# Two dense layers with experts on one core: each DRAM array laid out in the order in which it is transferred

## The chip, the cores and the metric

The kernel runs on one core of one Trainium2 chip. The metric is the time of one execution on the device in microseconds (us). The kernel before was run three times: the median is 110.33 us, the lowest 109.61 and the highest 110.71.

## The reference

x has the shape (2, 1024, 256): two sequences of 1024 tokens with 256 features. A sequence b picks one of 8 experts by `e = idx[b]`. All arrays are float32.

```
h  = gelu(x @ W1 + b1)                         # W1 256 x 1024
y  = concat(h @ W2 + b2, h @ We[e] + be[e])    # W2 1024 x 192, We[e] 1024 x 64
x1 = x + y
out = x1 + (x1 @ L1[e].T + l1b[e])             # L1[e] 256 x 256
```

## The kernel before

Everything is computed transposed: features lie on the 128 partitions, tokens along the row. The 2048 tokens form NT = 4 tiles of TOK = 512, a feature index splits into KI = 2 blocks of 128 rows, and the 1024 hidden features into NJ = 8 blocks. A step s stands for one tile and one hidden block, 32 steps in all. Each operand is split into a high part (fp32r) and a low part (the rest), and each product is the sum of three matmuls: high by high, low by high, high by low.

Each engine has its own program, written out by hand, and semaphores tie them together.

- TensorE warms up on a dummy tile, then runs `product_a(s)` (six matmuls of W1 with x, into `a_ps`), and three steps later (LAG = 3) `product_b` of the same step (six matmuls of W2 and the expert's columns with h, into `y_ps`). `product_c` (L1, into `z_ps`) follows each tile. The first `product_a` needs `w1_hi` of piece 0, `x_hi[0][0]` in two halves, and then `x_hi[0][1]` and `x_lo`. The first `product_b` needs `v_hi` and `v_lo` of piece 0, whose last 64 columns come from the expert's array `ex_raw`.
- ScalarE makes the high parts (`split_x_hi`, `split_w1_hi`, `split_v_hi`) and runs GELU twice a step. VectorE makes the low parts, and the residual sums.
- SyncE (SP) issues all of the large transfers from one queue, in this order: W1 piece 0 (128 KB), the two halves of x(0,0) (128 KB each), x(0,1) (256 KB), W1 pieces 1 and 2 (128, 256 KB), W2 piece 0 (192 KB), W1 piece 3 (256 KB). Then it waits for the expert indices, and issues the weights of expert 0 (512 KB), its biases (2 KB), W2 piece 1 (192 KB), W1 piece 4 (256 KB), W2 piece 2 (384 KB), x(1,0), x(1,1) (256 KB each), the second expert's weights, and the other four blocks of x. After that it waits for each output block (`o_ready`) and stores it. The last tile is stored in four blocks of 128 partitions by 256 tokens.

The layouts in DRAM before are as follows. Each partition's row of a transfer is contiguous; the pitch is the distance from one partition's row to the next.

| array | shape | row of a transfer | pitch |
|---|---|---|---|
| xT | (NT, P, KI, TOK) | 2 KB (halves 1 KB) | 4 KB |
| w1 | (P, NJ, KI, P) | 1 or 2 KB | 8 KB |
| w2 | (P, NJ, 192) | 1.5 or 3 KB | 6 KB |
| expert_w[e] | (P, 1024) | 4 KB | 4 KB |
| out | (NT, P, KI, TOK) | 2 KB (last tile 1 KB) | 4 KB |

Of the kernel before, what the change touches and what calls it, by code (L numbers as in the profile page):

```python
# [21 lines left out]
F32 = mybir.dt.float32  # L22
# [5 lines left out]
P = 128  # L28
TOK = 512
# [5 lines left out]
HALF = TOK // 2  # L35


def two_layer_kernel(nc, xT, idx, w1, b1, w2, expert_w, expert_b, out):


    NT, _, KI, _ = xT.shape
    _, NJ, _, _ = w1.shape
    B = idx.shape[1]
    E = expert_w.shape[0]
    SH = w2.shape[2]
    D = KI * P
    PART = D - SH
    OC = D // P
    TPB = NT // B
    STEPS = NT * NJ  # L50

    W1_PIECES = [(0, 1), (1, 2), (2, 4), (4, 6), (6, NJ)]
    V_PIECES = [(0, 2), (2, 4), (4, NJ)]

    def piece_of(pieces, j):
        return next(n for n, (lo, hi) in enumerate(pieces) if lo <= j < hi)

    with ExitStack() as ctx:
        def sb(name, shape, dt=F32):
            return ctx.enter_context(nc.sbuf_tensor(name, shape, dt))  # L60

        def sem(name):
            return ctx.enter_context(nc.semaphore(name))

        x_raw = sb("x_raw", [P, NT, KI, TOK])
        x_hi = sb("x_hi", [P, NT, KI, TOK], F32R)
        x_lo = sb("x_lo", [P, NT, KI, TOK], F32R)
        w1_raw = sb("w1_raw", [P, NJ, KI, P])
        w1_hi = sb("w1_hi", [P, NJ, KI, P], F32R)
        w1_lo = sb("w1_lo", [P, NJ, KI, P], F32R)  # L70
        w2_raw = sb("w2_raw", [P, NJ, SH])
        ex_raw = sb("ex_raw", [P, B, NJ * PART + KI * D])
# [10 lines left out]
        o_sb = sb("o_sb", [P, 2, OC, TOK])  # L83
# [11 lines left out]
        def columns(t):  # L95


            return [slice(0, TOK)] if t < NT - 1 else [slice(0, TOK // 2), slice(TOK // 2, TOK)]
# [13 lines left out]
        def out_count(t, c, n):  # L112

            return OC * t + n * OC + c + 1

        idx_in = sem("idx_in")
        b1_in = sem("b1_in")
        w1_in = [sem(f"w1_in{n}") for n in range(len(W1_PIECES))]
        x_in = [[sem(f"x_in{t}_{k}") for k in range(KI)] for t in range(NT)]
        x_first_in = sem("x_first_in")  # L120
        w2_in = [sem(f"w2_in{n}") for n in range(len(V_PIECES))]
        ex_in = [sem(f"ex_in{b}") for b in range(B)]
# [22 lines left out]
        stored = [sem(f"stored{n}") for n in range(2)]  # L145
# [3 lines left out]
        @block.sync  # L149
        def _(sp):  # L150
            def load_w1(n):
                lo, hi = W1_PIECES[n]
                sp.dma_start(w1_raw[:, lo:hi], w1[:, lo:hi]).then_inc(w1_in[n], 16)  # L153

            def load_w2(n):
                lo, hi = V_PIECES[n]
                sp.dma_start(w2_raw[:, lo:hi], w2[:, lo:hi]).then_inc(w2_in[n], 16)  # L157

            def load_x(t, k):
                sp.dma_start(x_raw[:, t, k], xT[t, :, k]).then_inc(x_in[t][k], 16)  # L160


            load_w1(0)
            sp.dma_start(x_raw[:, 0, 0, 0:HALF], xT[0, :, 0, 0:HALF]).then_inc(x_first_in, 16)
            sp.dma_start(x_raw[:, 0, 0, HALF:TOK], xT[0, :, 0, HALF:TOK]).then_inc(x_in[0][0], 16)
            load_x(0, 1)
            load_w1(1)
            load_w1(2)
            load_w2(0)
            load_w1(3)  # L170

            sp.wait_ge(idx_in, 16)

            def expert_of(b):
                return sp.value_load(idx_sb[0:1, b:b + 1], min_val=0, max_val=E - 1)  # L175

            def load_expert(b):
                e = bass.ds(expert_of(b), 1)
                sp.dma_start(ex_raw[:, b], expert_w[e].rearrange("e p n -> p (e n)")).then_inc(ex_in[b], 16)
                sp.dma_start(eb_col[:, b], expert_b[e].rearrange("e p n -> p (e n)")).then_inc(eb_in[b], 16)  # L180

            load_expert(0)
            load_w2(1)
            load_w1(4)
            load_w2(2)
            for t in range(1, NT):
                for k in range(KI):
                    load_x(t, k)
                if t < B:
                    load_expert(t)  # L190
            for t in range(NT):
                for n, cols in enumerate(columns(t)):
                    for c in range(OC):
                        sp.wait_ge(o_ready, out_count(t, c, n))
                        sp.dma_start(out[t, :, c, cols], o_sb[:, t % 2, c, cols]).then_inc(stored[t % 2], 16)
            for n in range(2):
                sp.wait_ge(stored[n], 16 * OC * sum(len(columns(t)) for t in range(n, NT, 2)))

        def w2_of(n):
            lo, hi = V_PIECES[n]  # L200
            return w2_raw[:, lo:hi]

        def we_of(b, n):
            lo, hi = V_PIECES[n]
            return ex_raw[:, b, 0:NJ * PART].rearrange("p (j c) -> p j c", j=NJ)[:, lo:hi]
# [10 lines left out]
        def _(act):  # L216
            def split_x_hi(t, k):
                act.wait_ge(x_in[t][k], 16)
                nc.scalar.activation(x_hi[:, t, k], x_raw[:, t, k], ACT.Copy).then_inc(x_hi_ready[t][k], 1)

            def split_w1_hi(n):
                lo, hi = W1_PIECES[n]
                act.wait_ge(w1_in[n], 16)
                nc.scalar.activation(w1_hi[:, lo:hi], w1_raw[:, lo:hi], ACT.Copy).then_inc(w1_hi_ready, 1)

            def split_v_hi(b, n):
                lo, hi = V_PIECES[n]
                act.wait_ge(w2_in[n], 16)
                nc.scalar.activation(v_hi[:, b, lo:hi, 0:SH], w2_of(n), ACT.Copy).then_inc(v_hi_ready, 1)
                act.wait_ge(ex_in[b], 16)  # L230
                nc.scalar.activation(v_hi[:, b, lo:hi, SH:D], we_of(b, n), ACT.Copy).then_inc(v_hi_ready, 1)

# [32 lines left out]
            def split_ahead(s):  # L265
# [12 lines left out]
                if j == 5 and t < NT - 1:  # L278
                    for k in range(KI):
                        split_x_hi(t + 1, k)  # L280
                if t == TPB - 1 and j < len(V_PIECES):
                    split_v_hi(1, j)
# [13 lines left out]
        def _(dve):  # L296
# [5 lines left out]
            def split_w1_lo(n):  # L302
                lo, hi = W1_PIECES[n]
                if n == 0:
                    dve.wait_ge(w1_first_ready, 1)
                else:
                    dve.wait_ge(w1_hi_ready, n)
                nc.vector.tensor_tensor(w1_lo[:, lo:hi], w1_raw[:, lo:hi], w1_hi[:, lo:hi].bitcast(F32),
                                        ALU.subtract).then_inc(w1_lo_ready, 1)

            def split_v_lo(b, n):
                lo, hi = V_PIECES[n]
                dve.wait_ge(v_hi_ready, 2 * (b * len(V_PIECES) + n) + 1)
                nc.vector.tensor_tensor(v_lo[:, b, lo:hi, 0:SH], w2_of(n),
                                        v_hi[:, b, lo:hi, 0:SH].bitcast(F32), ALU.subtract).then_inc(v_lo_ready, 1)
                dve.wait_ge(v_hi_ready, 2 * (b * len(V_PIECES) + n) + 2)
# [46 lines left out]
            nc.vector.memset(warm_act[:], 0.0).then_inc(warm_set, 1)  # L363
            lo, hi = W1_PIECES[0]
            dve.wait_ge(w1_in[0], 16)
# [47 lines left out]
        def _(pe):  # L413
# [4 lines left out]
            def product_a(s):  # L418

                t, j = divmod(s, NJ)  # L420
                if s >= A_BANKS:
                    pe.wait_ge(gelu_done, s - A_BANKS + 1)
                n = piece_of(W1_PIECES, j)
                bank = a_ps[s % A_BANKS]
# [128 lines left out]
```

## Time and profile before

| what | us |
|---|---|
| median of three runs | 110.33 |
| lowest and highest | 109.61, 110.71 |
| the profiled execution, its own time | 110.29 |
| its span (first to last instruction) | 108.4 |
| TensorE busy | 102.5 |
| ScalarE busy | 58.2 |
| VectorE busy | 53.6 |
| mean granted TensorE clock | 1.0 (full) |

The span lies inside the execution's own time; 1.9 us of the profiled execution lie around it. Busy time of matmuls is an upper figure, since they are pipelined. Data transfers run beside the engines. Each partition's row of a transfer shows in the trace as a packet, and each transfer adds 16 small ones that report its end.

### The profile page before, as it was taken

How to read it: one execution, taken by the hardware profiler on the slowest of the kernel's cores; microseconds unless marked ns; L12 is line 12 of the kernel's file. 1: busy time of each engine (PE TensorE's matmuls, PEld its weight loads, DVE VectorE, ACT ScalarE, POOL GpSimd, SP SyncE). 2: the span in 40 equal slices, each digit the busy share in tenths (PEclk: the TensorE clock that was granted, in tenths of full speed). 3: DMA queues.
4: the chain of work that ended last, by engine and by line, in shares of the span. 5: the costliest groups of instructions: out<-in, count | busy, mean ns of one | idle time of the engine just before them, and what ended most of it. 6: DMA issues, size and time to landing. Idle time of an engine off the chain costs nothing.

```text
span 108.4 us, 1289 instructions
## 1 busy us (share of the span) xinstructions
PE 102.5 (95%) x474; PEld 84.6 (78%) x474; DVE 53.6 (49%) x93; ACT 58.2 (54%) x102; POOL 1.4 (1%) x6
## 2 busy tenths in 40 slices
PE   6789899999999999999999999999999999999970
PEld 6558588888888888888888888888888888888860
DVE  0457587832569840672239320672239320273880
ACT  5167899964669623844449413844449413441410
POOL 5000000000000000000000000000000000000000
PEclk9999999999999999999999999999999999999999
DMA  2899995000000000004000000004000000005005
GB/s 62 260 234 309 357 401 217 6 0 0 0 0 0 3 3 0 0 34 166 0 0 0 0 0 0 0 21 178 0 0 0 0 0 0 0 5 188 6 7 187
DMA packets 4534, 7.17 MB, mean 66 GB/s; under 512 B 816, under 2 KB 2096, under 8 KB 4528
## 3 DMA queue, kind: packets, MB, share of 16 engines
q1 hardware_dynamic: 4464, 7.08, 19.2%
q8 instruction: 4, 0.07, 0.3%
q0 software_dynamic: 64, 0.00, 0.1%
q14 instruction: 2, 0.02, 0.1%
HBM read 4.99 MB, written 2.10 MB: 65 GB/s over the span
## 4 chain that ended last, share of the span: by engine, by line
PE 85%; DMA 5%; SPq 4%; DVE 1%; issue 1%; DVEq 0%; ACT 0%
PE y_ps L469 14%; PE y_ps L471 13%; PE y_ps L470 13%; PE a_ps L448 12%; PE a_ps L454 12%; PE a_ps L451 12%; DMA ex_raw<-expert_w 5%; PE z_ps L491 3%; PE z_ps L492 3%; PE z_ps L496 3%; SPq L153 2%; DVE o_sb L358 1%; SPq L175 1%; SPq L157 0%; SPq L160 0%
## 5 line engine op out<-in xcount | busy, mean ns | idle before, releaser
L328 DVE TENSOR_TENSOR h_lo<-h_full,h_hi 128x512 fp32r<-128x512 f32 x32 | 22.1, 691 | 40.5 <-ACT h_full L243 40.3
L242 ACT ACTIVATE h_hi<-a_ps,b_col 128x512 fp32r<-128x512 f32 x32 | 22.1, 692 | 35.3 <-PE a_ps L454 35.3
L469 PE MATMUL y_ps<-h_hi,v_lo 128*128 128x512 f32 x64 | 25.0, 390 | 0.4 <-DVE v_lo L317 0.4
L471 PE MATMUL y_ps<-h_lo,v_hi 128*128 128x512 f32 x64 | 24.9, 389 | 0.0
L470 PE MATMUL y_ps<-h_hi,v_hi 128*128 128x512 f32 x64 | 24.9, 389 | 0.0
L454 PE MATMUL a_ps<-x_hi,w_lo 128*128 128x512 f32 x62 | 24.1, 389 | 0.0
L451 PE MATMUL a_ps<-x_lo,w_hi 128*128 128x512 f32 x62 | 24.1, 389 | 0.0
L448 PE MATMUL a_ps<-x_hi,w_hi 128*128 128x512 f32 x62 | 24.1, 389 | 0.0
L243 ACT ACTIVATE h_full<-a_ps,b_col 128x512 f32<-128x512 f32 x32 | 22.0, 688 | 0.0
L469 PEld LDWEIGHTS y_ps<-h_hi,v_lo 128*128 128x128 f32 x64 | 12.0, 188 | 3.2 <-issue 0.8
L471 PEld LDWEIGHTS y_ps<-h_lo,v_hi 128*128 128x128 f32 x64 | 12.0, 188 | 2.5
L470 PEld LDWEIGHTS y_ps<-h_hi,v_hi 128*128 128x128 f32 x64 | 12.0, 188 | 2.5
L451 PEld LDWEIGHTS a_ps<-x_lo,w_hi 128*128 128x128 f32 x62 | 11.6, 188 | 2.5
L454 PEld LDWEIGHTS a_ps<-x_hi,w_lo 128*128 128x128 f32 x62 | 11.6, 188 | 2.4
L448 PEld LDWEIGHTS a_ps<-x_hi,w_hi 128*128 128x128 f32 x62 | 11.6, 188 | 2.4
L341 DVE SCALAR_TENSOR_TENSOR x_full<-y_ps,eb_col,x_raw 128x512 f32<-128x512 f32 (+1 forms) x10 | 6.0, 643 | 5.2 <-PE y_ps L471 5.2
L251 ACT ACTIVATE x_hi<-x_full 128x512 fp32r<-128x512 f32 (+1 forms) x10 | 5.3, 547 | 4.4 <-DVE x_full L341 4.3
L299 DVE TENSOR_TENSOR x_lo<-x_raw,x_hi 128x512 fp32r<-128x512 f32 x8 | 5.2, 687 | 1.2 <-ACT x_hi L258 0.7
L492 PE MATMUL z_ps<-x_hi,l_hi 128*128 128x512 f32 (+1 forms) x16 | 5.7, 362 | 0.0
L491 PE MATMUL z_ps<-x_hi,l_lo 128*128 128x512 f32 (+1 forms) x16 | 5.7, 362 | 0.0
L347 DVE TENSOR_TENSOR x_lo<-x_full,x_hi 128x512 fp32r<-128x512 f32 (+1 forms) x10 | 5.5, 582 | 0.3
L358 DVE SCALAR_TENSOR_TENSOR o_sb<-z_ps,eb_col,x_full 128x512 f32<-128x512 f32 (+1 forms) x8 | 5.1, 678 | 0.3 <-PE z_ps L496 0.3
(45 smaller groups left out, 57.7 us busy)
## 6 DMA issues: line engine op xcount, KB each, us to landing
x_raw<-xT SPq DMA_DIRECT2D x7, 256.0 KB, 6.3
out<-o_sb SPq DMA_DIRECT2D x6, 256.0 KB, 2.1
ex_raw<-expert_w SPq DMA_DIRECT2D x2, 512.0 KB, 6.1
w_raw<-w SPq DMA_DIRECT2D x3, 256.0 KB, 5.4
out<-o_sb SPq DMA_DIRECT2D x4, 128.0 KB, 1.8
w_raw<-w SPq DMA_DIRECT2D x2, 192.0 KB, 4.9
w_raw<-w SPq DMA_DIRECT2D x1, 384.0 KB, 6.3
w_raw<-w SPq DMA_DIRECT2D x2, 128.0 KB, 2.9
```

Of the source, the lines that this page charges most:

```text
L242: nc.scalar.activation(h_hi[:, s % H_SLOTS], a_ps[s % A_BANKS][:], ACT.Gelu, bias=b1_col[:, j:j + 1])
L243: nc.scalar.activation(h_full[:, s % H_SLOTS], a_ps[s % A_BANKS][:], ACT.Gelu, bias=b1_col[:, j:j + 1]).then_inc(gelu_done, 1)
L328: nc.vector.tensor_tensor(h_lo[:, n], h_full[:, n], h_hi[:, n].bitcast(F32), ALU.subtract).then_inc(h_ready, 1)
L358: nc.vector.scalar_tensor_tensor(o_sb[:, t % 2, c, cols], z_bank(c, n)[:, cols], eb_col[:, b, OC + c:OC + c + 1], x1_full[:, t % 2, c, col ...
L448: nc.tensor.matmul(bank[:], w1_hi[:, j, k], x_hi[:, t, k], start=(k == 0), stop=False)
L451: nc.tensor.matmul(bank[:], w1_hi[:, j, k], x_lo[:, t, k], start=False, stop=False)
L454: last = nc.tensor.matmul(bank[:], w1_lo[:, j, k], x_hi[:, t, k], start=False, stop=(k == KI - 1))
L469: nc.tensor.matmul(y_ps[c][:], v_lo[:, b, j, out_cols], h_hi[:, n], start=(j == 0), stop=False)
L470: nc.tensor.matmul(y_ps[c][:], v_hi[:, b, j, out_cols], h_hi[:, n], start=False, stop=False)
L471: last = nc.tensor.matmul(y_ps[c][:], v_hi[:, b, j, out_cols], h_lo[:, n], start=False, stop=(j == NJ - 1))
L491: nc.tensor.matmul(z, l1_lo[:, b, k, out_cols], hi, start=(k == 0), stop=False)
L492: nc.tensor.matmul(z, l1_hi[:, b, k, out_cols], hi, start=False, stop=False)
```

## The change

The host packs xT, w1 and w2 so that the rows of each single transfer stand right behind one another: the pitch becomes the row's own length. The transfers, their sizes, their order, their destinations and their semaphores stay. The output becomes (NT, KI, P, TOK): a store of a full tile's block writes 256 KB without a gap, and each 1 KB row of the last tile's stores has a pitch of 2 KB in place of 4 KB. The expert's array is laid out as before. The destination of the weight loads is written as a view with one dimension per partition. The core of the diff:

```diff
+W1_PIECES = [(0, 1), (1, 2), (2, 4), (4, 6), (6, 8)]
+V_PIECES = [(0, 2), (2, 4), (4, 8)]
+def x_pieces(NT, KI):
+    return [(0, 0, 0, HALF), (0, 0, HALF, TOK)] + [(t, k, 0, TOK) for t in range(NT) for k in range(KI) if t + k > 0]
...
+    def stretch(a, first, length):
+
+        return a[first * P:(first + length) * P].rearrange("(p n) -> p n", p=P)
...
             def load_w1(n):
                 lo, hi = W1_PIECES[n]
-                sp.dma_start(w1_raw[:, lo:hi], w1[:, lo:hi]).then_inc(w1_in[n], 16)
+                sp.dma_start(w1_raw[:, lo:hi].rearrange("p j k c -> p (j k c)"),
+                             stretch(w1, lo * KI * P, (hi - lo) * KI * P)).then_inc(w1_in[n], 16)
 
             def load_w2(n):
                 lo, hi = V_PIECES[n]
-                sp.dma_start(w2_raw[:, lo:hi], w2[:, lo:hi]).then_inc(w2_in[n], 16)
+                sp.dma_start(w2_raw[:, lo:hi].rearrange("p j c -> p (j c)"),
+                             stretch(w2, lo * SH, (hi - lo) * SH)).then_inc(w2_in[n], 16)
 
             def load_x(t, k):
-                sp.dma_start(x_raw[:, t, k], xT[t, :, k]).then_inc(x_in[t][k], 16)
+                sp.dma_start(x_raw[:, t, k], stretch(xT, (t * KI + k) * TOK, TOK)).then_inc(x_in[t][k], 16)
...
-            sp.dma_start(x_raw[:, 0, 0, 0:HALF], xT[0, :, 0, 0:HALF]).then_inc(x_first_in, 16)
-            sp.dma_start(x_raw[:, 0, 0, HALF:TOK], xT[0, :, 0, HALF:TOK]).then_inc(x_in[0][0], 16)
+            sp.dma_start(x_raw[:, 0, 0, 0:HALF], stretch(xT, 0, HALF)).then_inc(x_first_in, 16)
+            sp.dma_start(x_raw[:, 0, 0, HALF:TOK], stretch(xT, HALF, HALF)).then_inc(x_in[0][0], 16)
...
-                        sp.dma_start(out[t, :, c, cols], o_sb[:, t % 2, c, cols]).then_inc(stored[t % 2], 16)
+                        sp.dma_start(out[t, c, :, cols], o_sb[:, t % 2, c, cols]).then_inc(stored[t % 2], 16)
...
     xT = x.reshape(NT, TOK, KI, P).transpose(0, 3, 2, 1)
+    xT = np.concatenate([xT[t, :, k, lo:hi].ravel() for t, k, lo, hi in x_pieces(NT, KI)])
     w1 = W1.reshape(KI, P, NJ, P).transpose(1, 2, 0, 3)
+    w1 = np.concatenate([w1[:, lo:hi].ravel() for lo, hi in W1_PIECES])
     w2 = W2.reshape(NJ, P, D - PART).transpose(1, 0, 2)
+    w2 = np.concatenate([w2[:, lo:hi].ravel() for lo, hi in V_PIECES])
...
-    out = nc.dram_tensor("out", (NT, P, KI, TOK), F32, kind="ExternalOutput").ap()
+    out = nc.dram_tensor("out", (NT, KI, P, TOK), F32, kind="ExternalOutput").ap()
```

## Rows read from the trace of the kernel before

**Rows 1.** The page: busy time, and the 40 slices of 2.7 us.

```profile
PE 102.5 (95%) x474; PEld 84.6 (78%) x474; DVE 53.6 (49%) x93; ACT 58.2 (54%) x102; POOL 1.4 (1%) x6
...
PE   6789899999999999999999999999999999999970
...
DMA  2899995000000000004000000004000000005005
```

**Rows 2.** The chain that ended last: start us, length us, what.

```profile
5.45 5.85 DMA ex_raw<-expert_w
...
12.57 0.23 PE y_ps L470
...
105.55 0.39 DVE o_sb L358
```

**Rows 3.** TensorE and ScalarE in order of time, 4 to 13 us; brackets are idle.

```profile
4.81 0.47 PE L430 MATMUL a_ps<-x_hi,w_hi 128*128 128x512 f32 x1 [0.64 <-ACT x_hi L258]
...
6.33 0.50 PE L435 MATMUL a_ps<-x_hi,w_hi 128*128 128x512 f32 x1 [0.39 <-ACT x_hi L219]
...
7.39 0.63 ACT L224 ACTIVATE w_hi<-w_raw 128x512 fp32r<-128x512 f32 x1 [0.81 <-DMA w_raw<-w]
...
11.32 0.31 ACT L231 ACTIVATE v_hi<-ex_raw 128x128 fp32r<-128x128 f32 x1 [0.84 <-DMA ex_raw<-expert_w]
...
12.10 0.47 PE L469 MATMUL y_ps<-h_hi,v_lo 128*128 128x512 f32 x1 [0.43 <-DVE v_lo L317]
```

**Rows 4.** Busy time by engine, 12.1 to 103.9 us: length, PE, PEld, DVE, ACT, POOL, clock, DMA share, GB/s.

```profile
12.10:103.90 91.80, 91.80 (x413) 76.32 (x414) 46.30 (x76) 51.72 (x91) 0.00 (x0) 1.00 0.11 43
```

**Rows 5.** Issues on SP's queue in order of time, 1 to 6 us.

```profile
1.19 0.43 SPq L164 DMA_DIRECT2D x_raw<-xT  x1
1.66 0.42 SPq L165 DMA_DIRECT2D x_raw<-xT  x1
2.13 0.43 SPq L160 DMA_DIRECT2D x_raw<-xT  x1
...
5.45 0.35 SPq L179 DMA_DIRECT2D ex_raw<-expert_w  x1
```

**Rows 6.** Transfers issued in the first 5 us: count, size, median us from issue to landing.

```profile
x_raw<-xT SPq DMA_DIRECT2D x2, 128.0 KB, 2.5
x_raw<-xT SPq DMA_DIRECT2D x1, 256.0 KB, 3.5
```

**Rows 7.** DMA share and GB/s (last two columns) of stretches.

```profile
0.00:8.30 8.30, 6.23 (x40) 4.92 (x41) 3.00 (x9) 3.75 (x7) 1.42 (x6) 1.00 0.66 184
...
0.00:10.80 10.80, 8.73 (x51) 6.99 (x52) 4.85 (x12) 5.67 (x10) 1.42 (x6) 1.00 0.73 216
...
0.00:12.80 12.80, 10.31 (x57) 8.01 (x58) 5.60 (x13) 7.15 (x14) 1.42 (x6) 1.00 0.77 235
...
1.80:8.30 6.50, 5.43 (x35) 4.12 (x33) 2.88 (x7) 2.69 (x7) 0.68 (x2) 1.00 0.84 235
7.80:8.30 0.50, 0.50 (x3) 0.39 (x3) 0.24 (x1) 0.50 (x2) 0.00 (x0) 1.00 0.60 143
10.80:11.30 0.50, 0.50 (x4) 0.38 (x3) 0.46 (x1) 0.00 (x0) 0.00 (x0) 1.00 0.96 285
12.80:13.30 0.50, 0.50 (x3) 0.40 (x3) 0.48 (x1) 0.50 (x2) 0.00 (x0) 1.00 1.05 408
```

**Rows 8.** Packets of the stretch 1.8 to 2.3 us.

```profile
DMA packets 77, 0.08 MB, mean 156 GB/s; under 512 B 1, under 2 KB 77, under 8 KB 77
...
q1 hardware_dynamic: 77, 0.08, 60.1%
```

**Rows 9.** The page: SP's queue over the whole span, and the stores.

```profile
q1 hardware_dynamic: 4464, 7.08, 19.2%
...
out<-o_sb SPq DMA_DIRECT2D x6, 256.0 KB, 2.1
...
out<-o_sb SPq DMA_DIRECT2D x4, 128.0 KB, 1.8
```

More of the change, by code:

```diff
@@ L35 @@
 HALF = TOK // 2
+W1_PIECES = [(0, 1), (1, 2), (2, 4), (4, 6), (6, 8)]
+V_PIECES = [(0, 2), (2, 4), (4, 8)]
+def x_pieces(NT, KI):
+    return [(0, 0, 0, HALF), (0, 0, HALF, TOK)] + [(t, k, 0, TOK) for t in range(NT) for k in range(KI) if t + k > 0]
 def two_layer_kernel(nc, xT, idx, w1, b1, w2, expert_w, expert_b, out):
-    NT, _, KI, _ = xT.shape
-    _, NJ, _, _ = w1.shape
+    NT, KI, _, _ = out.shape
+    NJ = b1.shape[1]
     B = idx.shape[1]
     E = expert_w.shape[0]
-    SH = w2.shape[2]
+    SH = w2.shape[0] // (NJ * P)
     D = KI * P
@@ L50, in two_layer_kernel @@
     STEPS = NT * NJ
-    W1_PIECES = [(0, 1), (1, 2), (2, 4), (4, 6), (6, NJ)]
-    V_PIECES = [(0, 2), (2, 4), (4, NJ)]
+    def stretch(a, first, length):
+        return a[first * P:(first + length) * P].rearrange("(p n) -> p n", p=P)
     def piece_of(pieces, j):
@@ L551 @@
     got = np.asarray(r.results[0]["out"])
-    return np.ascontiguousarray(got.transpose(0, 3, 2, 1)).reshape(B, N, D)
+    return np.ascontiguousarray(got.transpose(0, 3, 1, 2)).reshape(B, N, D)
```

## The prediction, written before the change was run

> **What bounds the kernel now.** I read the busy times and the slices first. TensorE is busy for 102.5 of 108.4 us, and its digit is below 9 only in the first six slices and the last two; the DMA engines are loaded in the first seven slices, and after that only now and then [rows 1]. A change of layouts touches transfers alone, so the question is where a transfer ends a wait of TensorE. From 12.10 us to 103.9 us there is no such place: TensorE is busy for all 91.80 us, at full clock, with the DMA engines at a share of 0.11 [rows 4]. That stretch is 413 matmuls long whatever the arrays look like. What is left is a head of 12.1 us and a tail.
>
> The chain of waits tells which transfer ends the head: it runs over SP's issues and its wait for the indices to the expert's weights, issued at 5.45 us and landed 5.85 us later, then over one split on ScalarE and one on VectorE to the first `product_b` at 12.10 us [rows 2, 3]. The instructions in order of time show a second wait right behind it. TensorE stood idle for only 0.43 us ahead of that matmul [rows 3]; had the expert's weights been there at once, `product_b` would have begun at 12.10 - 0.43 = 11.67 us, when `product_a` of steps 0 to 3 is through. And that row of products hangs on x: the first matmul at 4.81 us waited for the split of x(0,0), whose second half landed at 4.2 us; the third, at 6.33 us, waited for the split of x(0,1), whose data came at 5.6 us [rows 3, 5, 6]. From 6.33 us on, the wait of ScalarE for W1 piece 2 (0.81 us, to 7.39 us) is the one that nearly shows: the split takes 0.63 us, and its matmuls come about 0.7 us behind it (third product at 8.8 us, by six matmuls a product at 0.23 us each [rows 2, 3]).
>
> So two chains race to the start of `product_b`: x(0,1), then four products (free at 11.67 us), and the expert's weights (12.10 us). The gain is 12.10 minus the later of the two.
>
> **What the transfers are limited by.** From 1.8 to 8.3 us they move 235 GB/s at a share of 0.84 [rows 7]. Two later stretches can be compared. Adding up the queue in its order, W1 piece 4 occupies the bytes from 2.23 to 2.49 MB, and x(1,0) and x(1,1) those from 2.89 to 3.41 MB. By the running means, 216 GB/s x 10.8 us = 2.33 MB were moved by 10.8 us and 235 x 12.8 = 3.01 MB by 12.8 us [rows 7] (up to 0.09 MB of them instructions). So at 10.8 to 11.3 us mostly W1 rows of 2 KB with a pitch of 8 KB are read, at 285 GB/s, and at 12.8 to 13.3 us x rows of 2 KB with a pitch of 4 KB, at 408 GB/s, both with the engines full (0.96 and 1.05) [rows 7]. Same row length, wider pitch, 30% slower. That is the one thing in this trace that speaks for the change. It is weak: the two stretches also differ in their neighbours (the 16-byte rows of the biases and 1.5 KB rows of W2 are close to the first).
>
> **The change, part by part.**
>
> - Packets. A packet is a partition's row before and after: SP's queue shows 4464 [rows 9], which is 31 transfers x (128 + 16) = 4464, the two fully contiguous expert reads included at 128 each. A contiguous source doesn't merge rows into larger packets there, so I count no change in number or size. What can change is how long a packet takes.
> - Issue on SP. The expert's contiguous read took 0.35 us to issue, the pitched ones 0.43 [rows 5]. The first came after a pause, the others back to back, so I take 0.43 for all: no change. The other bound is 0.08 us on each of the three issues ahead of x(0,1), 0.24 us on that chain.
> - The load pace. The lower bound of the gain is nothing, the upper is that all pitched rows move as x does at 12.8 us. I take a pace 10% better, a third of the difference between 285 and 408, because half of the early bytes are x, whose pitch of 4 KB is already the good case, and because the 1 KB rows of the first transfers took 0.601 x 16 x 500 / 77 = 62 ns each [rows 8] with engines that were idle for 40% of the time: there it is the issue every 0.47 us of 128 KB (279 GB/s) that limits, and the layout has no say.
> - Chain of x: W1 piece 0 and all of x tile 0 are 640 KB = 0.655 MB; at 235 GB/s 2.8 us. 10% of that is 0.28 us, so x(0,1) lands at 5.3 us and the four products end at 11.4 us.
> - Chain of the expert: 1472 KB = 1.51 MB stand ahead of it in the queue, 6.4 us at 235 GB/s; 10% is 0.64 us. Its own 512 KB keep their layout. `product_b` could start at 12.10 - 0.64 = 11.46 us.
> - The later one is 11.46 us, a gain of 0.64 us. ScalarE doesn't stand in the way: it waited 0.84 us for the expert's weights [rows 3], and its later work (W1 piece 4, W2 piece 2, GELU) follows that landing.
> - Loads of x tiles 1 to 3 and the second expert: needed from about 20 us on, landed by 18 us; nothing. If they came late the 91.80 us would show it.
> - Stores of tiles 0 to 2: TensorE is full beside them; nothing. The cover is `o_sb` with two slots, so a store may take a whole tile's 25 us in place of 2.1 to 2.5.
> - The last stores: the last one is issued after the last sum ends at 105.94 us and lands 1.8 us later; a 256 KB store takes 2.1 [rows 2, 9], so 128 KB more cost 0.3 us, and all but that is fixed. A tenth of 0.3 us is 0.03; both bounds, a third better or worse, are 0.1 us.
>
> The sum against the profiled execution: 110.29 - 0.64 - 0.03 = 109.6 us; that execution lies 0.04 us under the median. I forecast 109.7 us.
>
> The Trainium skill has a rule against a gain here, in "DMA: Bandwidth & Descriptors", section "Latency and other measured facts": in copies of rows with a large pitch, the rate falls only from pitches in the megabytes, and at 512 KiB it is still full. By it, pitches of 4 to 8 KB cost nothing, and the sum would be 110.3 us. This case's rows of W1 and x differ (285 against 408 GB/s) at pitches far below, so the trace doesn't plainly agree, and I keep the rule's outcome as rival A.
>
> **The rivals.**
>
> A. Nothing changes: the pitch has no part in the pace, and the early transfers are slow for another reason. For it: up to 8.3 us, where rows of x and of W1 both pass, the mean of 235 GB/s lies below that of either late stretch, so something beside the pitch limits there, and the contiguous expert read begins at 143 GB/s [rows 7]. Against it: 285 against 408. 110.3 us.
>
> B. The pitch is all of it: every row moves at 400 GB/s. Then x(0,1), issued at 2.13 us, lands after 2.5 us like the halves before it [rows 5, 6] and not after 3.5; the products end at 11.67 - 1.0 = 10.67 us. The 1.51 MB ahead of the expert take 3.8 us and not 6.4, so its weights are there more than 1.4 us sooner, and x sets the start: 12.10 - 10.67 = 1.43 us of gain, 108.9 us. Against it: in their first half microsecond the engines are busy for 0.60 of the time only [rows 8], for want of issued work, and no pitch explains that. The skill's "Advanced Engine Details and Errata", section on clock domains, puts an unobstructed 1 KiB descriptor at 42 to 43 ns, which, set against the 62 ns of the trace, would leave room for this case.
>
> C. Slower: without gaps the sixteen engines read the same few stretches of memory at the same time and get in one another's way. The place is the head, the sign for it the dip at 7.8 to 8.3 us, 143 GB/s at a share of 0.60, where the contiguous expert read starts [rows 7]. Taken half way, 190 GB/s: the 0.655 MB up to x(0,1) take 3.45 us for 2.8 (+0.65), the 1.51 MB ahead of the expert 7.9 for 6.4 (+1.5); `product_b` starts at 13.6 us and the time is 110.29 + 1.5 = 111.8 us. It decides from the point at which the pace of the first 1.5 MB falls below 235 GB/s. Against it: the dip is short. By the running means, 184 x 8.3 = 1.53 MB were moved by 8.3 us and 2.33 MB by 10.8 [rows 7], so the rest of the expert read and what followed it went at 0.81 MB / 2.5 us = 322 GB/s.
>
> **How the numbers follow.** Forecast (a gain of 0.2 to 1.0 us) 0.50; A 0.23; B 0.18; C 0.09. Three runs of the kernel before spread over 1.1 us, so about 1% (1.1 us: below 109.2 or above 111.4) is what a measurement tells from no change. Faster by over 1% is B and the far end of the forecast, 0.18 + 0.06 = 0.24. Slower by over 1% is most of C, 0.07. The rest, 0.69, is within 1%. The range goes from 108.7 us (B, with the 0.24 us of the issues) to 111.0 us (A with its scatter, and the mild part of C); it leaves out half of C and a little of B, about 0.1 in all.
>
> **What would show it.** In the profile after: landing of x(0,1) near 3.2 us for 3.5 (2.5 in B, 3.5 in A, over 4 in C); the expert's landing near 5.2 us for 5.85; the first `product_b` near 11.5 us; 1.8 to 8.3 us near 260 GB/s; a y_ps stretch still of 91.8 us; 4464 packets on SP's queue. The forecast is wrong if the packet count changes, if issue times move, or if another wait (W1 piece 2 on ScalarE) takes the place of x in the row of products.

## Result and profile after

The changed kernel takes 109.53 us (median of 22 runs, 109.27 to 111.32); the kernel before takes 110.74 us over 22 runs beside it. The ratio is 0.9908, with a 95% interval of 0.988 to 0.9937: 0.9% faster, about 1.0 us. Here and below, a ratio leaves out a kernel's runs that lie more than 1.5% above its fastest, six of the changed kernel's. Over all 22 runs the means are 110.02 and 110.62 us, 0.6 us apart. So 1.0 us is the upper figure of the gain and 0.6 us the lower one; what parts the runs comes back below.

The profiled execution took 109.72 us for 110.29 before, 0.57 us less, with a span of 107.9 us. I read it in the order of the prediction. First the page: busy time, the slices, SP's queue and the stores.

```profile
PE 102.4 (95%) x474; PEld 84.7 (79%) x474; DVE 53.5 (50%) x93; ACT 58.1 (54%) x102; POOL 1.4 (1%) x6
...
PE   6879999999999999999999999999999999999970
...
DMA  2899992000000000013000000014000000004005
...
q1 hardware_dynamic: 4464, 7.08, 18.6%
...
out<-o_sb SPq DMA_DIRECT2D x6, 256.0 KB, 2.1
...
out<-o_sb SPq DMA_DIRECT2D x4, 128.0 KB, 1.8
```

SP's queue still has 4464 packets and the last stores still take 1.8 us [rows 9]. The loads end a slice sooner: the seventh digit of the DMA row is 2 and was 5 [rows 1]. Next the stretches (last two columns: DMA share and GB/s).

```profile
0.00:9.60 9.60, 7.54 (x46) 6.06 (x47) 4.01 (x11) 5.38 (x10) 1.42 (x6) 1.00 0.73 231
0.00:10.40 10.40, 8.34 (x49) 6.72 (x50) 4.81 (x12) 5.67 (x10) 1.42 (x6) 1.00 0.76 239
1.80:8.30 6.50, 5.44 (x35) 4.22 (x33) 3.27 (x7) 3.03 (x8) 0.68 (x2) 1.00 0.89 288
9.80:10.30 0.50, 0.50 (x4) 0.42 (x3) 0.50 (x2) 0.08 (x1) 0.00 (x0) 1.00 0.98 321
12.80:13.30 0.50, 0.50 (x4) 0.41 (x3) 0.50 (x2) 0.50 (x3) 0.00 (x0) 1.00 1.01 410
11.56:103.36 91.80, 91.80 (x414) 76.32 (x414) 46.29 (x76) 51.69 (x91) 0.00 (x0) 1.00 0.11 41
```

The early pace rose from 235 to 288 GB/s [rows 7]. By the order of the queue the bytes of W1 piece 4 now pass between 9.6 and 10.4 us (2.22 and 2.49 MB by the running means), at 321 GB/s for 285. And the stretch from the first `product_b` on is the same 91.80 us of full TensorE, moved to an earlier start [rows 4]. The head in order of time:

```profile
3.92 0.42 ACT L270 ACTIVATE x_hi<-x_raw 128x256 fp32r<-128x256 f32 x1 [1.68 <-DMA x_raw<-xT]
...
4.48 0.64 PE L442 MATMUL a_ps<-x_hi,w_hi 128*128 128x512 f32 x1 [0.31 <-ACT x_hi L270]
...
5.67 0.63 ACT L231 ACTIVATE x_hi<-x_raw 128x512 fp32r<-128x512 f32 x1 [1.34 <-DMA x_raw<-xT]
...
6.36 0.50 PE L447 MATMUL a_ps<-x_hi,w_hi 128*128 128x512 f32 x1 [0.75 <-ACT x_hi L231]
...
10.78 0.31 ACT L243 ACTIVATE v_hi<-ex_raw 128x128 fp32r<-128x128 f32 x1 [0.89 <-DMA ex_raw<-expert_w]
...
11.31 0.39 PE L466 MATMUL a_ps<-x_hi,w_lo 128*128 128x512 f32 x1
...
11.56 0.47 PE L481 MATMUL y_ps<-h_hi,v_lo 128*128 128x512 f32 x1
```

The first matmul starts 0.33 us sooner than in [rows 3], but the third, which needs x(0,1), starts at 6.36 us, where it was 6.33. What had moved is the expert: its split starts at 10.78 us for 11.32, and `product_b` at 11.56 for 12.10 [rows 3], without idle time ahead of it. The gain of 0.54 us at that matmul is all but 0.03 of the 0.57 us of the execution. The chain that ended last runs over x(0,1) now and over the expert's weights no longer [rows 2]:

```profile
2.13 3.52 DMA x_raw<-xT
```

### The profile page after: what moved, and what is told of

Its sections match the earlier page's. It is cut to its first block, busy times and chain, and to the rows that moved or that the text cites. A ratio compares the mean times of both kernels' runs of the same rounds, so it can differ in the third digit from the quotient of the medians.

```text
span 107.9 us, 1289 instructions
## 1 busy us (share of the span) xinstructions
PE 102.4 (95%) x474; PEld 84.7 (79%) x474; DVE 53.5 (50%) x93; ACT 58.1 (54%) x102; POOL 1.4 (1%) x6
## 3 DMA queue, kind: packets, MB, share of 16 engines
q1 hardware_dynamic: 4464, 7.08, 18.6%
## 4 chain that ended last, share of the span: by engine, by line
PE 90%; DMA 3%; DVE 1%; SPq 1%; ACT 1%; DVEq 0%; issue 0%
PE y_ps L481 14%; PE y_ps L483 13%; PE y_ps L482 13%; PE a_ps L466 13%; PE a_ps L460 13%; PE a_ps L463 13%; DMA x_raw<-xT 3%; PE z_ps L503 3%; PE z_ps L504 3%; PE z_ps L508 3%; DVE o_sb L370 1%; ACT x_hi L231 1%; PE a_ps L447 0%; PE a_ps L450 0%; SPq L176 0%; SPq L177 0%
```

## The experiments

The kernels were timed in three groups (`inputs_only` to `x_only`, `fill_gaps` to `pitch_x4`, the last four), each group on one chip beside the kernel before, whose medians there were 110.88, 110.59 and 110.52 us. In all of them the computation is complete.

**Which arrays.** Three kernels take a part of the change, one takes the rest.

`inputs_only`, the change without its output layout:

```diff
-                        sp.dma_start(out[t, c, :, cols], ...)
+                        sp.dma_start(out[t, :, c, cols], ...)
```

> x, W1 and W2 are packed as in the change, the output stays as before. If the whole gain comes from the loads (theory), the ratio to the kernel before is about 0.991 and the first product_b starts near 11.6 us, with the expert's weights landing 5.3 us after issue. If the output layout has a part in it (rival), the ratio is nearer to 1, at 0.995 or above.

Measured: 109.54 us, ratio 0.9891 (0.9856 to 0.9927). The whole gain is there. Its profile is one in which TensorE ran at half pace in the head (below), so the start of `product_b` can't be compared; 1.8 to 8.3 us moved 293 GB/s, and the expert's weights landed after 4.7 us.

`output_only`, the kernel before with this one line and the output's shape changed:

```diff
-                        sp.dma_start(out[t, :, c, cols], ...)
+                        sp.dma_start(out[t, c, :, cols], ...)
```

> Only the output is laid out by tile and row block. Theory: ratio 0.999 to 1.001, first product_b at 12.1 us, last stores 1.8 us from issue to landing, because all stores but the last four lie beside a full TensorE. Rival: the last stores land sooner than 1.6 us and the ratio is 0.998 or less.

Measured: 110.33 us, ratio 0.9971 (0.9941 to 1.0001); `product_b` at 12.21 us, the last stores 1.8 us from issue to landing. The interval just reaches 1, and the last stores didn't move: no effect is shown, and one of up to 0.6% isn't excluded by the times. The profile has a warning in it. The loads are those of the kernel before, with 233 GB/s in 1.8 to 8.3 us, and yet the expert's weights landed after 5.3 us, as early as in the changed kernel. What held `product_b` back here was W1 piece 2, whose split began at 8.28 us for 7.39. So single landings scatter by half a microsecond between executions, and a landing in one profile is weak evidence.

`weights_only`, W1 and W2 packed, x and the output as before; `x_only`, x packed alone:

```diff
 # weights_only, against the changed kernel (the halves of x(0,0) and the output likewise)
-                sp.dma_start(x_raw[:, t, k], stretch(xT, (t * KI + k) * TOK, TOK))
+                sp.dma_start(x_raw[:, t, k], xT[t, :, k])
```

> Only W1 and W2 are packed (their pitches were the widest, 8 and 6 KB); x keeps its pitch of 4 KB. Theory: the pace of a row depends on its pitch, and x at 4 KB is already good, so this has nearly the whole gain: ratio 0.991 to 0.994, product_b by 11.7 us, 1.8 to 8.3 us at 270 GB/s or more. Rival (what counts is that a transfer reads one stretch, whatever it was): x's 640 of the first 1472 KB matter as much, and about half of the gain is seen, 0.995 to 0.997.

> Only x is packed. Theory: little, ratio 0.997 to 1.000, product_b at 11.9 to 12.1 us, 1.8 to 8.3 us near 240 GB/s. Rival: as for the weights, half of the gain, 0.995 to 0.997.

Measured: `weights_only` 110.55 us, ratio 0.9916 (0.987 to 0.9962); `x_only` 110.09 us, ratio 0.9958 (0.992 to 0.9996). The profiles tell them apart better than the ratios, whose intervals overlap. With the weights packed 1.8 to 8.3 us move 271 GB/s, the expert's weights land after 5.0 us and `product_b` starts at 11.36 us. With x packed it is 232 GB/s, 5.3 us and 11.59 us. So the early pace is the weights' doing, and `weights_only` is where the theory had it. The time is less clear. `x_only` missed the theory (a ratio of 0.997 or more, `product_b` at 11.9 us or later) and fell into the rival's range; the halves of x(0,0) landed after 2.4 and 2.3 us for 2.5. By the means of all 12 runs, 110.31 and 110.25 us, the two are alike. How the gain divides between weights and x isn't shown.

**TensorE at half pace in the head.** The median of `weights_only` lies above that of `x_only`, though its ratio is lower. The single runs say why: of the 12 runs of `weights_only`, five lie at 109.25 to 109.58 us and six at 110.67 to 111.36. The changed kernel has 14 runs at 109.27 to 109.72 and 8 at 110.66 to 111.32. The profile of `inputs_only` (110.86 us) shows a run of the upper group. TensorE in order of time:

```profile
4.47 0.77 PE L442 MATMUL a_ps<-x_hi,w_hi 128*128 128x512 f32 x1 [0.30 <-ACT x_hi L270]
...
6.24 0.79 PE L447 MATMUL a_ps<-x_hi,w_hi 128*128 128x512 f32 x1 [0.23 <-ACT x_hi L231]
...
8.11 0.63 PE L460 MATMUL a_ps<-x_hi,w_hi 128*128 128x512 f32 x1
8.53 0.63 PE L463 MATMUL a_ps<-x_lo,w_hi 128*128 128x512 f32 x1
8.96 0.63 PE L466 MATMUL a_ps<-x_hi,w_lo 128*128 128x512 f32 x1
9.39 0.45 PE L460 MATMUL a_ps<-x_hi,w_hi 128*128 128x512 f32 x1
...
9.91 0.40 PE L466 MATMUL a_ps<-x_hi,w_lo 128*128 128x512 f32 x1
10.14 0.39 PE L460 MATMUL a_ps<-x_hi,w_hi 128*128 128x512 f32 x1
10.37 0.39 PE L463 MATMUL a_ps<-x_lo,w_hi 128*128 128x512 f32 x1
...
12.89 0.39 PE L481 MATMUL y_ps<-h_hi,v_lo 128*128 128x512 f32 x1
```

To 9.4 us the matmuls start 0.43 us apart, after that 0.23 us: 512 columns in 0.43 us are 1.2 columns a nanosecond, which is TensorE's lower level (1.2 GHz); in 0.23 us they are 2.2, near its upper one (2.4 GHz). The column of the granted clock shows 1.00 for this stretch all the same:

```profile
6.00:9.00 3.00, 2.77 (x8) 2.19 (x8) 1.72 (x3) 1.71 (x5) 0.00 (x0) 1.00 0.92 328
10.00:13.00 3.00, 3.00 (x15) 2.46 (x14) 2.68 (x6) 3.00 (x9) 0.00 (x0) 1.00 1.02 375
```

`product_b` comes 1.33 us later than in the profile of the changed kernel, and this time data aren't late: the only waits for them are the 0.30 and 0.23 us in the rows above. The load on the DMA engines doesn't part the two levels either: it was 328 GB/s in the slow stretch and 375 in the fast one. To see whether idle time decides it, `fill_gaps` fills the head of the changed kernel with dummy matmuls:

```diff
-WARM = 28
+WARM = 31
...
                     nc.tensor.matmul(bank[:], w1_hi[:, 0, 0], x_lo[:, 0, 0], start=False, stop=False)
+                    warm_up(6)
                     pe.wait_ge(x_hi_ready[0][1], x_hi_parts(0, 1))
```

> The changed kernel with more dummy matmuls: 31 and not 28 ahead of the first product, and 6 in the wait for x(0,1). The runs of the changed kernel fall into two groups, near 109.4 and near 111.0 us, and the profile of inputs_only shows matmuls of the head at half pace. Theory: what parts the groups is whether TensorE is at full pace when the products begin, and idle time in the head decides that; then the group near 111 thins out (1 run in 10 or fewer, 8 of 22 before) and the lower group stays within 0.3 us of 109.4. Rival: the groups come from transfers that land later; then both groups stay, in the same shares.

Measured: 109.47 us, all 12 runs between 109.21 and 109.85 us, mean 109.50 for 110.02 of the changed kernel; ratio 0.9927 (0.9895 to 0.996). The upper group is gone and the lower one stayed where it was, so what TensorE does in the head decides it, and not the landings. Its own profile still has the first two product matmuls at half pace (to 5.8 us), and in other kernels with the same dummies a profile at half pace came back (below).

That it is the idle time isn't shown. The edit does two things, more work ahead of the first product and smaller gaps, and the profiles speak against a plain rule on gaps. Ahead of the first and the third product matmul TensorE stood idle for 0.30 and 0.23 us in `inputs_only`, which stayed at half pace to 9.4 us, and for 0.31 and 0.75 us in the changed kernel, which was at full pace by 6.4 us. `weights_only` was at full pace from its first product matmul, behind a longer gap:

```profile
5.07 0.47 PE L442 MATMUL a_ps<-x_hi,w_hi 128*128 128x512 f32 x1 [0.90 <-ACT x_hi L270]
```

**The dip at 3.4 to 4.2 us.** The changed kernel moves 96 GB/s there, and x(0,1) lands no sooner than before. The first suspect was the load of b1, 4 KB in rows of 32 bytes. `b1_late`:

```diff
+            pool.wait_ge(x_in[0][0], 16)
             pool.dma_start(b1_col[:], b1).then_inc(b1_in, 16)
```

> The changed kernel, but the load of b1 on GpSimd's queue (rows of 32 bytes) waits until the second half of x(0,0) has landed. In the changed kernel the transfers drop to 96 GB/s at 3.4 to 4.2 us, while packets of b1 take 17% of the engines. Theory: that small transfer holds up x(0,1); without it x(0,1) lands 3.0 us or less after its issue (3.5 in the changed kernel) and the lower group of runs goes to 109.0 us. Rival: the dip is a pause in the supply of packets on SP's queue; then x(0,1) still takes 3.4 to 3.5 us and nothing changes.

Measured: 109.99 us, ratio 1.0001 (0.9957 to 1.0044), the lowest run at 109.72. Three of the 12 runs lie in the upper group, and the lower one didn't go to 109.0 us. x(0,1) landed after 3.2 us, the stretch had 200 GB/s. But `fill_gaps`, with b1 where it was, had 196 GB/s and 2.9 us, so the dip is no mark of b1: it comes and goes between executions of the same transfers. What the edit cost (the lowest run is 0.45 us above that of the changed kernel) shows in the chain of waits of `b1_late`: b1 itself landed 3.92 us after its late issue, GELU waited for it, and the chain of `product_b` ran over it.

```profile
4.33 3.92 DMA b_col<-b
8.25 0.02 issue
8.27 0.69 ACT h_hi L255
8.96 0.59 ACT h_full L256
9.55 0.02 issue
9.57 0.69 DVE h_lo L341
...
11.68 0.47 PE y_ps L482
```

**Issue or pace.** `x01_on_act` takes x(0,1) out of SP's row of issues:

```diff
 # ScalarE's first instruction
+            act.dma_start(x_raw[:, 0, 1], stretch(xT, TOK, TOK)).then_inc(x_in[0][1], 16)
```

> The changed kernel, but x(0,1) is issued by ScalarE as its first instruction and not by SP as the fourth. Theory: x(0,1) is late because of its place in the issues, not because of the pace of its rows; then it lands by 4.7 us (5.65 in the changed kernel), the third matmul starts by 5.5 us, and the lower group of runs goes to 108.7 us or less. Rival: the early transfers are limited by pace; then the first half of x(0,0) lands as much later as x(0,1) lands sooner, and the time stays at 109.4 us.

Measured: 111.64 us, every run above 110, a mean of 111.79 us for 110.49 of the kernel before (ratio 1.0046, 0.9995 to 1.0098). Neither theory had so long a time. x(0,1), issued at 0.74 us, landed after 3.3 us, at 4.0 us and no longer at 5.65. The others came later: W1 piece 0 landed after 3.0 us for 2.1, and the second half of x(0,0) after 4.0 us for 2.2. This is the row of its split, and the first product behind it:

```profile
5.68 0.42 ACT L270 ACTIVATE x_hi<-x_raw 128x256 fp32r<-128x256 f32 x1 [3.02 <-DMA x_raw<-xT]
...
6.24 0.77 PE L442 MATMUL a_ps<-x_hi,w_hi 128*128 128x512 f32 x1 [2.07 <-ACT x_hi L270]
```

So transfers that are under way together share the engines: what one gains another loses, here the more urgent one. Pace isn't the only limit, though. To 4.2 us the transfers moved 147 GB/s here, for 111 in the changed kernel and 129 in `fill_gaps`, so the place in the row of issues has a part in it as well. And the products ran at half pace, behind 2.07 idle us.

**Adjoining rows, or the pitch?** The change does two things at once: rows adjoin, and the pitches of 4 to 8 KB are gone. `pitch_x4` goes the other way, with every pitch of x, W1 and W2 four times as wide as before:

```diff
+    w1 = np.concatenate([w1, np.zeros((P, 3 * NJ, KI, P), w1.dtype)], axis=1)
+    xT = np.concatenate([xT, np.zeros((NT, P, 3 * KI, TOK), xT.dtype)], axis=2)
+    w2 = np.concatenate([w2, np.zeros((P, 3 * NJ, D - PART), w2.dtype)], axis=1)
```

> The kernel before with every pitch of x, W1 and W2 four times as wide (16, 32 and 24 KB), the gaps filled with zeros that nobody reads. Theory: a row costs more the wider the pitch; then 1.8 to 8.3 us move at most 220 GB/s, the expert's weights land over 6.0 us after issue, and the ratio to the kernel before is 1.003 to 1.02. Rival: only whether rows adjoin matters; then it is the kernel before, 0.998 to 1.002.

Measured: 111.26 us, ratio 1.0032 (0.9983 to 1.0081), with 287 GB/s in 1.8 to 8.3 us and the expert's weights after 4.2 us. Neither theory had that: wide pitches, and a pace as good as packed. But 10 of 12 runs lay above 110.6 us, and the profile has TensorE at half pace to 10.3 us, so the layouts had to be compared with the head filled. Four kernels with the dummies of `fill_gaps`: `fill_before`, `fill_pitch_x4`, `fill_pitch_x2` (`1 *` in place of `3 *` above), and `fill_pad`, its loads packed but for 256 unused bytes behind each row, its output as before:

```diff
+    def stretch(a, n, first, length):
+        begin = (first + n * PAD) * P
+        return a[begin:begin + (length + PAD) * P].rearrange("(p n) -> p n", p=P)[:, 0:length]
```

> The kernel before with the dummy matmuls of fill_gaps, so that TensorE is at full pace in every run and the layouts can be compared without that. Theory: the layouts are worth what the landings say, about 0.6 us: median 110.0 us beside 109.47 of fill_gaps, all runs within 0.6 us, none above 110.6. Rival (the layout's gain was mostly fewer runs at half pace): median 109.6 us, no more than 0.2 us above fill_gaps.

> pitch_x4 with the dummy matmuls of fill_gaps. In pitch_x4 the loads moved at 287 GB/s in 1.8 to 8.3 us, as fast as packed ones, though the runs were slow with TensorE at half pace. Theory (the early pace suffers from the pitches of 4 to 8 KB and not from wider ones): 1.8 to 8.3 us at 275 GB/s or more, the time within 0.3 us of fill_gaps (109.5). Rival (a wider pitch costs more, and pitch_x4 looked fast only because TensorE ran at half pace beside it): below 250 GB/s and 110.2 us or more.

> The same with the pitches of x, W1 and W2 twice those of before (8, 16, 12 KB). If pace improves with the pitch beyond 8 KB, it lies between: 240 to 275 GB/s in 1.8 to 8.3 us, 109.6 to 110.0 us. If the pitch has no part in it, it is fill_before.

> Packed as in the change, but each partition's row of x, W1 and W2 is followed by 256 unused bytes, and the output is laid out as before. If what helps is that rows adjoin (the rule behind the change), the gain is gone: W1 piece 0 lands 2.4 us after its issue and the time is that of fill_before. If the pitches of 4 to 8 KB are what hurts, it stays: 2.0 to 2.1 us, 275 GB/s or more in 1.8 to 8.3 us, 109.5 us.

Measured, with `fill_gaps` of the group before (same chip) beside them (x(0,1) and expert: us from issue to landing in the profile; `product_b`: its start there):

| kernel | median us | all 12 runs | 1.8 to 8.3 us, GB/s | x(0,1) | expert | `product_b` |
|---|---|---|---|---|---|---|
| `fill_gaps` (packed) | 109.47 | 109.21 to 109.85 | 280 | 2.9 | 5.3 | 11.55 |
| `fill_pad` | 109.68 | 109.17 to 111.59 | 277 | 3.5 | 5.6 | 11.90 |
| `fill_before` | 110.09 | 109.42 to 111.43 | 232 | 3.3 | 5.7 | 12.00 |
| `fill_pitch_x4` | 110.30 | 109.53 to 111.95 | 282 | 4.0 | 4.8 | 13.25 |
| `fill_pitch_x2` | 111.46 | 110.21 to 114.36 | 244 | 4.1 | 5.2 | 12.18 |

The ratios to the kernel before are 0.9922 (0.9886 to 0.9959) for `fill_pad`, 0.9957 (0.9919 to 0.9995) for `fill_before`, 0.9969 (0.993 to 1.0008) for `fill_pitch_x4` and 1.0038 (0.999 to 1.0087) for `fill_pitch_x2`. The rows of the table's fourth column, in the order `fill_gaps`, `fill_before`, `fill_pad`, `fill_pitch_x2`, `fill_pitch_x4`:

```profile
1.80:8.30 6.50, 6.47 (x46) 5.29 (x44) 3.33 (x7) 3.21 (x8) 0.68 (x2) 1.00 0.95 280
```

```profile
1.80:8.30 6.50, 6.08 (x45) 4.91 (x43) 2.67 (x7) 2.48 (x7) 0.69 (x2) 1.00 0.77 232
```

```profile
1.80:8.30 6.50, 6.11 (x44) 4.88 (x42) 3.26 (x7) 3.06 (x8) 0.68 (x2) 1.00 0.94 277
```

```profile
1.80:8.30 6.50, 5.29 (x42) 4.24 (x40) 2.65 (x6) 1.83 (x6) 0.68 (x2) 1.00 0.86 244
```

```profile
1.80:8.30 6.50, 6.11 (x40) 4.95 (x38) 3.10 (x7) 2.41 (x6) 0.68 (x2) 1.00 0.91 282
```

The first `product_b` of `fill_gaps`, `fill_before` and `fill_pad`:

```profile
11.55 0.47 PE L482 MATMUL y_ps<-h_hi,v_lo 128*128 128x512 f32 x1 [0.16 <-DVE v_lo L329]
```

```profile
12.00 0.47 PE L470 MATMUL y_ps<-h_hi,v_lo 128*128 128x512 f32 x1 [0.42 <-DVE v_lo L317]
```

```profile
11.90 0.47 PE L483 MATMUL y_ps<-h_hi,v_lo 128*128 128x512 f32 x1 [0.26 <-DVE v_lo L330]
```

First, the layout by itself is worth about half a microsecond: 0.62 us between the medians of `fill_before` and `fill_gaps`, 0.45 us between the starts of `product_b` in their profiles. The intervals of the two ratios overlap, but nine of the 12 runs of `fill_before` lie above the highest of `fill_gaps`.

Second, the early pace goes with the layout of the loads, and adjoining rows aren't needed for it. It repeats from profile to profile, whatever TensorE did: 235, 233 and 232 GB/s with the layouts of before (the kernel before, `output_only`, `fill_before`), 288, 293, 285 and 280 packed (the changed kernel, `inputs_only`, `b1_late`, `fill_gaps`), 287 and 282 at four times the pitch. With 256 bytes behind each row it is 277, and W1 piece 0 lands after 2.1 us as when packed. In time `fill_pad` has 0.41 of the 0.62 us by the medians, its interval overlaps that of `fill_before`, and its profile has `product_b` only 0.10 us sooner. Whether adjoining is worth the rest of the time isn't shown.

Third, it isn't "the wider the worse": four times the pitch gives a packed pace over the head as a whole, but a late x(0,1). Twice the pitch gives 244 GB/s and a median 1.4 us above `fill_before`. How much of that is transfers isn't shown: its runs lie far apart, and the profile is of one of the four lowest (110.39 us), with `product_b` just 0.18 us later than in `fill_before`. Why the pitches of before are bad isn't settled.

The pace of `fill_pitch_x4` and `fill_pitch_x2` came as expected and the times did not. Nor do the dummies bring TensorE to full pace in every run, as `fill_before` had assumed: it has a run at 111.43 us, and the profile of `fill_pitch_x4` is at half pace to 9.6 us, behind a gap of just 0.39 us.

## Why the prediction was right, and where it wasn't

- The place: right. `product_b` moved from 12.10 to 11.56 us, and the stretch of 91.80 us behind it is as full as before. The 0.64 us forecast for it were 0.54.
- The pace: the mechanism held, the term was undersized. I took 10% from the two late stretches (285 and 408 GB/s). The W1 stretch rose by 13% (321), but the 6.5 us from 1.8 us on by 23% (288 for 235). I had written off the first transfers as limited by the issue alone. They weren't: W1 piece 0 landed after 2.1 us for 2.4 and the halves of x(0,0) after 2.2 for 2.5, with issue times unchanged. And `x01_on_act` shows that a transfer started early makes the others late.
- The chain of the expert: its split came 0.54 us sooner (10.78 for 11.32), forecast 0.64. Here two errors cancel, and that is luck. With the measured pace my own sum (1.51 MB at 288 for 235 GB/s) gives 1.2 us. The sum takes the landing to move by all the time that the bytes ahead of it save, and the landing moved by less than half of that. Where the rest went isn't shown; `output_only` had the expert's weights after 5.3 us with no load packed at all.
- The chain of x: missed. x(0,1) was to land at 5.3 us; it landed at 5.65 as before, and the third matmul started 0.03 us later. By my sum, with 11.67 us as the end of the four products, the gain would then have been 0.43 us. It was more since 11.67 us was wrong too: I had taken it from the idle time ahead of `product_b`, 0.43 us, which counts from the modelled end of a matmul (0.39 us long). The next one can start 0.23 us after the last, at 11.29 + 0.23 = 11.52 us. In the profile after, the products are through at 11.31 + 0.23 = 11.54 us and `product_b` follows at 11.56. The two chains now end together: the last part of `v_lo` was done at 11.96 us before, 0.14 us ahead of `product_b`, and is done at 11.41 us now, which with the same 0.14 us gives 11.55.
- Packets, issue times, the stores: as forecast, 4464, 0.43 us, 1.8 us.
- What I didn't have at all is TensorE's half pace. It is in no row of the profile before, where the products ran at full pace. Eight of 22 runs of the changed kernel lie in the upper group, and which runs of before are at half pace can't be told from their times. So 109.7 us for a measured 109.53 has luck in it: the median falls into the lower group, while the mean is 110.02 us.
- Rival A, nothing changes: ruled out by `inputs_only` and by `fill_gaps` against `fill_before`. The Trainium skill, in "DMA: Bandwidth & Descriptors", section "Latency and other measured facts", has 207 GB/s at a row pitch of 512 KiB, near the 214 of its padded case, in copies of rows of 16 KiB. That narrower pitches of short rows are free was my own inference, and these runs contradict it: with rows of 1 to 3 KB, pitches of 4 to 8 KB gave 232 GB/s and packed ones 280. The measurement decides.
- Rival B, all rows at 400 GB/s: no. The early pace went to 288.
- Rival C, packed reads in one another's way: no. There is a dip at 3.4 to 4.2 us (96 GB/s for 226), but 0 to 10.4 us moved 239 GB/s for 213.

## What to carry to other kernels

Where the start of a kernel hangs on loads, the layout in DRAM is worth a try even at unchanged packet sizes, and it is read from the pace of the early stretch and the landing of the transfer that ends the first wait. Test a packed layout against one with a small gap before giving "one stretch" the credit. A single landing in a single profile says little; the pace of the early stretch repeated within 5%. And look at single runs, not at the median alone: the two groups of runs of the changed kernel are 1.6 us apart in their means, the profile from the upper one shows TensorE at half pace in the head, and nine more dummy matmuls took 0.5 us off the mean (110.02 to 109.50 us, measured in different groups), about what the layout brought.

## What the runs showed of the hardware

- TensorE can run at its lower level for the first 9.4 us, with the start of matmuls 0.43 us apart for 0.23, while the granted clock of the stretch reads 1.00. In both kinds of run it had done 28 dummy matmuls and stood idle for 0.3 us; a second gap of 0.23 us went with half pace, one of 0.75 us with full pace. With 31 and 6 dummies 12 of 12 runs of the packed kernel stayed low, while a profile of the kernel with four times the pitch was at half pace all the same.
- Rows of 1 to 3 KB: 232 GB/s at pitches of 4, 8 and 6 KB, 244 at twice these, 282 at four times, 277 with 256 bytes behind each row, 280 packed (1.8 to 8.3 us, head filled).
- A 4 KB load in rows of 32 bytes took 3.92 us to land when issued at 4.33 us, with the other transfers under way; issued at 1.92 us it took 3.2 us.
- A 256 KB load started at 0.74 us from a second queue delayed a 128 KB load issued at 1.66 us from 2.2 to 4.0 us from issue to landing.
